# Folding the 64-wide last block of a ternary feed-forward network into full 128-wide products

**Profile.** How to read it: one execution, slowest core, us unless ns; L and a number is a source line. 1 busy time by engine, 2 the same in 40 slices (tenths; PEclk the granted TensorE clock), 3 DMA queues, 4 the chain that set the end, 5 groups by cost and what they waited for, 6 DMA issues and landing times.

```text
span 332.2 us, 9138 instructions
## 1 busy us (share of the span) xinstructions
PE 303.8 (91%) x3810; PEld 199.2 (60%) x3810; DVE 246.8 (74%) x586; ACT 174.2 (52%) x322; POOL 43.9 (13%) x67
## 2 busy tenths in 40 slices
PE   0799999999999997899978999998999999998996
PEld 0376687878888886796435455555555534444454
DVE  5964477787878769687998955577888856889662
ACT  1148966474757572665532654443655564726440
POOL 4000031010101010104000053893000000000000
PEclk9999999999999999999999999999999999999999
DMA  6990000000000000000000000000000000000002
GB/s 196 333 360 27 2 4 3 2 4 2 5 2 4 2 2 2 4 3 3 2 0 0 3 0 1 2 0 4 1 3 4 1 4 1 2 0 0 12 22 95
DMA packets 7136, 9.27 MB, mean 28 GB/s; under 512 B 1221, under 2 KB 5957, under 8 KB 7097
## 3 DMA queue, kind: packets, MB, share of 16 engines
q1 hardware_dynamic: 7096, 8.70, 8.0%
HBM read 7.59 MB, written 1.05 MB: 26 GB/s over the span
## 4 chain that ended last, share of the span: by engine, by line
PE 64%; DVE 20%; ACT 10%; issue 4%; DMA 1%; SPq 0%; DVEq 0%; ACTq 0%
PE bank L399 10%; PE bank L666 8%; PE bank L556 7%; PE bank L648 6%; PE bank L568 5%; PE bank L678 5%; PE bank L608 4%; PE bank L431 3%; PE bank L344 2%; PE bank L697 2%; ACT scratch L836 2%; PE bank L390 2%; PE bank L358 2%; PE bank L469 2%; DVE scratch L1320 2%
## 5 line engine op out<-in xcount | busy, mean ns | idle before, releaser
L1395 DVE TENSOR_REDUCE nmx<-bank 128x4 f32<-128x1024 f32 x32 | 37.6, 1213 | 13.9 <-PE bank L648 13.7
L1002 ACT ACTIVATE scratch<-bank 128x512 f32<-128x512 f32 x64 | 33.6, 599 | 24.1 <-PE bank L666 24.1
L556 PE MATMUL bank<-xnT,W 128*128 128x512 f16 (+1 forms) x192 | 43.9, 380 | 2.4 <-DVE scratch L1320 1.7
L556 PEld LDWEIGHTS bank<-xnT,W 128*128 128x128 f16 (+1 forms) x192 | 18.1, 100 | 26.1 <-issue 6.2
L399 PE MATMUL bank<-xnT,Wq 128*128 128x128 f32 x256 | 31.8, 279 | 2.0 <-DVE scratch L1236 2.0
L399 PEld LDWEIGHTS bank<-xnT,Wk 128*128 128x128 f32 x256 | 30.9, 196 | 3.1 <-ACT scratch L863 1.8
L399 PE MATMUL bank<-xnT,Wk 128*128 128x128 f32 x256 | 32.0, 280 | 0.7 <-ACT scratch L863 0.7
L666 PE MATMUL bank<-region 32*128 32x512 f32 x128 | 31.8, 631 | 0.8 <-ACT region L976 0.8
L399 PEld LDWEIGHTS bank<-xnT,Wq 128*128 128x128 f32 x256 | 30.0, 192 | 4.0 <-DVE scratch L1236 3.5
L927 ACT ACTIVATE scratch<-bank 128x512 f32<-128x512 f32 (+1 forms) x24 | 14.3, 594 | 27.0 <-PE bank L556 27.0
L568 PE MATMUL bank<-W,region 128*128 128x256 f16 x192 | 25.0, 273 | 2.3 <-DVE Xe L1333 1.6
(11 more groups left out here) (152 smaller groups left out, 536.2 us busy)
## 6 DMA issues: line engine op xcount, KB each, us to landing
Wk<-in_wk SPq DMA_DIRECT2D x1, 1024.0 KB, 7.2
Wq<-in_wq SPq DMA_DIRECT2D x1, 1024.0 KB, 7.3
out<-Xe SPq DMA_DIRECT2D x8, 128.0 KB, 1.7
region<-in_w1t SPq DMA_DIRECT2D x1, 704.0 KB, 8.5
region<-in_w2t SPq DMA_DIRECT2D x1, 704.0 KB, 9.4
region<-in_w3t SPq DMA_DIRECT2D x1, 640.0 KB, 9.1
Xe<-in_x SPq DMA_DIRECT2D x4, 128.0 KB, 2.2
Xe<-in_x SPq DMA_DIRECT2D x1, 512.0 KB, 4.2
```

What stands on the lines that cost most here:

```text
L556: last = nc.tensor.matmul(bank[0:r, up_bank(g) + j, :], w[:, k, m * P:m * P + r], xp[:, k, c * HT:(c + 1) * HT], start=(k == 0 and part == ...
L1002: nc.scalar.activation(prob[:, u % SLOTS, s % 2, :], bank[:, SCORE_BANKS[s], :], ACT.Exp, scale=HD ** -0.5).then_inc(sems["prob_in"], 1)
L1395: nc.vector.tensor_reduce(to[:, 2 * pair:2 * pair + 2, half, :], bank[:, b0:b0 + 2, :].rearrange("p j (i k) -> p j i k", i=2), AX_X, ALU.m ...
```

**Old kernel.**

| What | Value |
|---|---|
| Median of 3 runs | 333.7 us (333.69 to 334.25) |
| Profiled execution: time, span | 334.0 us, 332.2 us |
| PE busy | 303.8 us (91%) |
| DVE busy | 246.8 us (74%) |
| ACT busy | 174.2 us (52%) |
| Up products (L556) | 192, 43.9 us busy |
| Down products (L568) | 192, 25.0 us busy |
| First network's ups and downs | about 154 to 201 us from the span's start |
| Second network's ups and downs | about 291 to 330 us |
| Last load of ternary weights: issue start; longest landing of the four | 14.6 us; 10.6 us |

**Task.**

```python
def _quantize(w):
    gamma = jnp.mean(jnp.abs(w))
    return jnp.clip(jnp.round(w / (gamma + EPS)), -1.0, 1.0)
...
x1 = _bitlinear(x, w1)              # w1, w2: 704 x 256
x2 = _bitlinear(x, w2)
hidden = jax.nn.sigmoid(x1) * x2
return _bitlinear(hidden, w3)       # w3: 256 x 704
...
x = x + _L0_attn_a_ref(_layernorm(x, axis=-1), ...)
x = x + _L0_ffn_ref(_layernorm(x, axis=-1), w1, w2, w3)
x = x + _L0_attn_b_ref(_layernorm(x, axis=-1), ...)
x = x + _L0_ffn_ref(_layernorm(x, axis=-1), w1, w2, w3)
```

**Patch.** The two up weights stand side by side in one tile `Wu`, the second with its 64-column last block first. The last 64 columns of w1 and of w2 are then neighbours, and one group of 4 products gives both, w1's in rows 0 to 63 of the bank and w2's in rows 64 to 127. The elementwise steps of a last block work on rows 64 to 127, and `low` writes rows 0 to 63 of `hTh`, so high and low part are stacked in 128 rows; the last 64 rows of w3 are loaded twice, and one down product replaces two. Loading, summing and quantising address the new layout. In the part of `weights_below` and `quantise` that is left out, the same two VectorE instructions work on the new views, the last part on 128 rows in place of 64.

```diff
--- before.py
+++ after.py
@@ -91,8 +91,7 @@
         hTl = region[:, HID:2 * HID].bitcast(F16).rearrange("p (m t) -> p m t", m=FT)
         qT = region[:, 2 * HID:2 * HID + QB * NTOK].rearrange("p (r t) -> p r t", r=QB)
         kT = region[:, 2 * HID + QB * NTOK:].rearrange("p (r t) -> p r t", r=KB)
-        W1 = sb("W1", [P, KC, F], F16)
-        W2 = sb("W2", [P, KC, F], F16)
+        Wu = sb("Wu", [P, KC, 2 * F], F16)
         W3 = sb("W3", [P, FT, D], F16)
         Wqkv = sb("Wqkv", [P, KC, QK + VH * HD])
         Wob = sb("Wob", [P, KC, D])
@@ -239,14 +238,20 @@
         x_v = x.rearrange("b (t p) d -> p (b t) d", p=P)
         out_v = out.rearrange("b (t p) d -> p (b t) d", p=P)
         FULL = (FT - 1) * P
-        raw_parts = ((raw1, W1, P, 0, KC * F), (raw2, W2, P, 0, KC * F),
-                     (raw3, W3, P, 0, (FT - 1) * D), (raw3, W3, F - FULL, (FT - 1) * D, FT * D))
+        TAIL = F - FULL
+        raw_parts = ((raw1[:, :, :], Wu[:, :, 0:F]), (raw2[:, :, :], Wu[:, :, F:2 * F]),
+                     (raw3[:, 0:FT - 1, :], W3[:, 0:FT - 1, :]), (raw3[:, FT - 1:, :], W3[:, FT - 1:, :]))
+
+        def like(flat, raw):
+
+            return flat[:, 0:raw.shape[1] * raw.shape[2]].rearrange("p (k n) -> p k n", k=raw.shape[1])
 
         Y_BANK, O_BANK, U_BANK = [7] * NT, [7] * NT, [6] * NT
         Y_BANK[NT - 3], O_BANK[NT - 1], U_BANK[NT - 1] = 6, 0, 1
 
         def rows_of(m):
-            return min(P, F - m * P)
+
+            return slice(0, P) if m < FT - 1 else slice(TAIL, P)
 
         UNITS = B * VH
         PAIRS = VH
@@ -314,9 +319,11 @@
             sp.dma_start(lnw[:, :], ln_w.partition_broadcast(P)).then_inc(w_gla, 16)
             sp.dma_start(lnb[:, :], ln_b.partition_broadcast(P)).then_inc(w_gla, 16)
             sp.dma_start(raw1, chunks(w1t)).then_inc(w_ffn, 16)
-            sp.dma_start(raw2, chunks(w2t)).then_inc(w_ffn, 16)
+            sp.dma_start(raw2[:, :, TAIL:], chunks(w2t[:, 0:FULL])).then_inc(w_ffn, 16)
+            sp.dma_start(raw2[:, :, 0:TAIL], chunks(w2t[:, FULL:])).then_inc(w_ffn, 16)
             sp.dma_start(raw3[:, 0:FT - 1, :], chunks(w3t[0:FULL, :])).then_inc(w_ffn, 16)
-            sp.dma_start(raw3[0:F - FULL, FT - 1, :], w3t[FULL:F, :]).then_inc(w_ffn, 16)
+            for half in (slice(0, TAIL), slice(TAIL, P)):
+                sp.dma_start(raw3[half, FT - 1, :], w3t[FULL:F, :]).then_inc(w_ffn, 16)
             for w, a, b in ((bwq, 0, QH * HD), (bwk, QH * HD, QK), (bwv, QK, QK + VH * HD)):
                 sp.dma_start(Wqkv[:, :, a:b], chunks(w)).then_inc(w_att, 16)
             for j in range(4):
@@ -546,15 +553,15 @@
             def up(s, g):
 
                 c, m = g // FT, g % FT
-                r = rows_of(m)
                 pe.wait_ge(sems[f"xl_in{s}"], KC * (c + 1))
                 if g >= 2:
                     pe.wait_ge(sems[f"hid_in{s}"], g - 1)
-                for j, w in enumerate((W1, W2)):
+                firsts = (m * P, F + TAIL + m * P) if m < FT - 1 else (FULL,)
+                for j, a in enumerate(firsts):
                     for k in range(KC):
                         for part, xp in enumerate((xh, xl)):
-                            last = nc.tensor.matmul(bank[0:r, up_bank(g) + j, :],
-                                                    w[:, k, m * P:m * P + r], xp[:, k, c * HT:(c + 1) * HT],
+                            last = nc.tensor.matmul(bank[:, up_bank(g) + j, :], Wu[:, k, a:a + P],
+                                                    xp[:, k, c * HT:(c + 1) * HT],
                                                     start=(k == 0 and part == 0), stop=(k == KC - 1 and part == 1))
                 last.then_inc(sems[f"up_ps{s}"], 1)
 
@@ -562,12 +569,10 @@
                 if blocks[0] == 0 and t >= 2:
                     pe.wait_ge(sems[f"res_in{s}"], t - 1)
                 for m in blocks:
-                    r = rows_of(m)
                     pe.wait_ge(sems[f"hl_in{s}"], FT * (t // HTT) + m + 1)
-                    for part, hp in enumerate((hTh, hTl)):
-                        last = nc.tensor.matmul(bank[:, 6 + t % 2, 0:D], hp[0:r, m, t * P:(t + 1) * P],
-                                                W3[0:r, m, :], start=(m == 0 and part == 0),
-                                                stop=(m == FT - 1 and part == 1))
+                    for part, hp in enumerate((hTh, hTl) if m < FT - 1 else (hTh,)):
+                        last = nc.tensor.matmul(bank[:, 6 + t % 2, 0:D], hp[:, m, t * P:(t + 1) * P],
+                                                W3[:, m, :], start=(m == 0 and part == 0), stop=(m == FT - 1))
                 if blocks[-1] < FT - 1:
                     return
                 last.then_inc(sems[f"down_ps{s}"], 1)
@@ -891,12 +896,13 @@
                     gate_y(n - 1)
                 if n == 0:
 
-                    act.wait_ge(w_ffn, 64)
-                    for j, (raw, _w, rows, a, b) in enumerate(raw_parts):
+                    act.wait_ge(w_ffn, 96)
+                    for j, (raw, _w) in enumerate(raw_parts):
                         if j:
                             act.wait_ge(summed, j)
-                        nc.scalar.activation(junk[0:rows, 0:b - a], raw.rearrange("p k n -> p (k n)")[0:rows, a:b],
-                                             ACT.Abs, accum_out=asum[0:rows, j:j + 1]).then_inc(summed, 1)
+                        rows = TAIL if j == len(raw_parts) - 1 else P
+                        nc.scalar.activation(like(junk, raw)[0:rows], raw[0:rows], ACT.Abs,
+                                             accum_out=asum[0:rows, j:j + 1]).then_inc(summed, 1)
 
             def sigmoid_y(n):
                 act.wait_ge(sems["z_in"], n + 1)
@@ -924,13 +930,14 @@
                 act.wait_ge(sems[f"up_ps{s}"], g + 1)
                 if g >= 2:
                     act.wait_ge(sems[f"hid_in{s}"], g - 1)
-                nc.scalar.activation(sg[0:r, g % 2, :], bank[0:r, up_bank(g), :], ACT.Sigmoid,
+                gate_rows = slice(0, r.stop - r.start)
+                nc.scalar.activation(sg[r, g % 2, :], bank[gate_rows, up_bank(g), :], ACT.Sigmoid,
                                      scale=1.0 / XS).then_inc(sems[f"sig_in{s}"], 1)
 
             def high(s, g):
                 c, m, r = g // FT, g % FT, rows_of(g % FT)
                 act.wait_ge(sems[f"hid_in{s}"], g + 1)
-                nc.scalar.activation(hTh[0:r, m, c * HT:(c + 1) * HT], hf[0:r, g % 2, :],
+                nc.scalar.activation(hTh[r, m, c * HT:(c + 1) * HT], hf[r, g % 2, :],
                                      ACT.Copy).then_inc(sems[f"hh_in{s}"], 1)
 
             turned_y(NT - 2)
...
@@ -1318,14 +1322,15 @@
                 if g >= 2:
                     dve.wait_ge(sems[f"hl_in{s}"], g - 1)
                 nc.vector.scalar_tensor_tensor(
-                    out=hf[0:r, g % 2, :], in0=bank[0:r, up_bank(g) + 1, :], scalar=HS / XS,
-                    in1=sg[0:r, g % 2, :], op0=ALU.mult, op1=ALU.mult).then_inc(sems[f"hid_in{s}"], 1)
+                    out=hf[r, g % 2, :], in0=bank[r, up_bank(g) + (g % FT < FT - 1), :], scalar=HS / XS,
+                    in1=sg[r, g % 2, :], op0=ALU.mult, op1=ALU.mult).then_inc(sems[f"hid_in{s}"], 1)
 
             def low(s, g):
                 c, m, r = g // FT, g % FT, rows_of(g % FT)
                 dve.wait_ge(sems[f"hh_in{s}"], g + 1)
                 tok = slice(c * HT, (c + 1) * HT)
-                nc.vector.tensor_tensor(hTl[0:r, m, tok], hf[0:r, g % 2, :], hTh[0:r, m, tok],
+                to = hTl[r, m, tok] if m < FT - 1 else hTh[0:TAIL, m, tok]
+                nc.vector.tensor_tensor(to, hf[r, g % 2, :], hTh[r, m, tok],
                                         ALU.subtract).then_inc(sems[f"hl_in{s}"], 1)
 
             def residual(s, t):
```

More of the change, by code:

```diff
@@ L1181, in weights_below @@
             def weights_below(j):
-                raw, _w, rows, a, b = raw_parts[j]
-                r = raw.rearrange("p k n -> p (k n)")[0:rows, a:b]
+                raw, _w = raw_parts[j]
                 k = min(j, 2)
@@ L1187, in weights_below @@
                     dve.wait_ge(ternary, j)
-                nc.vector.tensor_scalar(qtmp[0:rows, 0:b - a], r, thr[0:rows, 3 + k:4 + k], None,
+                nc.vector.tensor_scalar(like(qtmp, raw), raw, thr[:, 3 + k:4 + k], None,
                                         ALU.is_lt).then_inc(below, 1)
             def quantise(j):
-                raw, w, rows, a, b = raw_parts[j]
-                r = raw.rearrange("p k n -> p (k n)")[0:rows, a:b]
-                q = w[:, :, :].rearrange("p k n -> p (k n)")[0:rows, a:b]
+                raw, w = raw_parts[j]
                 k = min(j, 2)
                 dve.wait_ge(below, j + 1)
-                nc.vector.scalar_tensor_tensor(out=q, in0=r, scalar=thr[0:rows, k:k + 1], in1=qtmp[0:rows, 0:b - a],
+                nc.vector.scalar_tensor_tensor(out=w, in0=raw, scalar=thr[:, k:k + 1], in1=like(qtmp, raw),
```

**Estimate beforehand.** TensorE, or a hand-over between TensorE, ScalarE and VectorE, was taken to set the time. Savings of 1.7 us in the second network and 0.85 us in the first, all told 2.5 us, gave 331.2 us, range 330.3 to 332.4.

**Effect.** The kernel now needs 1.1% less time.

| | before | after |
|---|---|---|
| Median | 333.98 us (333.69 to 334.74, 4 runs) | 330.31 us (329.86 to 330.96, 4 runs) |
| Ratio of after to before | | 0.9888, 95% interval 0.9862 to 0.9914 |
| Profiled execution: time, span | 334.0 us, 332.2 us | 330.96 us, 329.1 us |
| PE busy | 303.8 us | 295.9 us |
| Up products | 192, 43.9 us busy | 176, 40.3 us busy |

What follows compares the result with a forecast made beforehand.

Steps and rivals of the forecast that it cites:

- the price of what a token tile loses in the down products: One of 12 down products goes in each of 16 token tiles, priced at 6.13/48 = 0.13 us each.
- the elementwise work had been said to keep its length: Elementwise steps of both networks: no change in length, as the free sizes stay.
- the last up block gives its time whole in the second network and about half in the first: Last tail block of each network: 0.95 us whole in the second, about 0.5 us in the first, where qkv awaits ScalarE.
- the other up block of the second network gives nothing: First tail block (start 304.73): saves nothing, as TensorE waits for VectorE's xnT until 306.81 anyway.
- tiles 2 and 3 of the second network give nothing: Down tiles run while block 11's elementwise chain lasts, so they save nothing.
- tiles 0, 1 and 4 to 7 of the second network lie on the path: Second network's down tiles: tiles 0 and 1 give 0.26 us, tiles 4 to 7 give 0.52 us.
- In the first network, tiles 4 to 7: First network's down tiles 4 to 7: up to 0.5 us saved, of which VectorE's work may keep 0.1 to 0.2.
- The limit that was named: VectorE's own work per tile in the first network's tiles 4 to 7, said to keep 0.1 to 0.2 us.
- nothing saved ahead of the second half's start (179.95 us) counts: First network's first half: VectorE is the limit and the second half starts on its xnT, so earlier savings are lost.
- the added weight transfers are hidden: Weight loading: two more transfers in smaller pieces, landing about 10 us before their first reader at 35.8 us.
- The way to a slower kernel that had been named: Second up weight's row-split load lands over 10 us later, ScalarE waits in gated attention: 335 us; slower at chance 0.03.

Runs made afterwards that it cites:

- the down fold alone: Changed kernel with the last up block kept as two groups of 4 products, both at rows 64 to 127 of their banks: 331.98 us, ratio 0.9941.

**Why the prediction was wrong.**

Forecast were 2.5 us and 331.2 us; the kernel gained 3.7 us and took 330.31 us. The direction held, but as a ratio the result, 0.989, lies beyond the best case of the range (330.3/333.7 = 0.990). The step that failed is the price of what a token tile loses in the down products. It had been put at 0.13 us (6.13/48), the average of a stretch in which 40 products were on 128 rows and 8 on 64. A tile in fact fell from 1.51 to 1.20 us, by 0.31 us. A second step failed the other way: the elementwise work had been said to keep its length, and with the last block on rows 64 to 127 it cost 0.63 us.

The main cause of the gain is that the two 64-row products of each tile are gone, and with them the pauses at which TensorE changed between weights on 128 and on 64 rows. With a twelfth product put back on all 128 rows a tile took 1.31 us, and the kernel 331.12 us. With the same twelve products, two of them on 64 rows, it took 1.51 us, and the kernel 333.45 us. With only eleven products, one of them on 64 rows, it took 1.40 us. So a tile pays about 0.20 us for going to 64 rows and back, whether one or two products are there, and 0.11 us for the product itself. The profile before the change also shows the place: the weight loads stand idle for 0.21 us ("issue") ahead of the two 64-row loads and again ahead of the full one behind them. The forecast spread this over all products. The Trainium skill, "TensorEngine Tiling (Array Packing)", Key Properties, says that changing the tiling mode drains the TensorE. If going from 128 to 64 rows is such a change, the tile times agree with it; that the pause is a drain was not shown by any run.

The gain put together from single differences, in us from the first 64x64 products (about 24 us) to the last residual. "Neither fold" has the layout and the rows 64 to 127 of the changed kernel, but 8 up and 12 down products as before; "up fold" has 4 up products and 12 down products, two on 64 rows:

| Part | Kernels compared | us |
|---|---|---|
| Last block moved to rows 64 to 127 | before to neither fold | +0.63 |
| Last up block in 4 products, not 8 | neither fold to up fold | -1.51 |
| No switch to 64 rows and back in the down tiles | up fold to twelve full products | -2.12 |
| One down product fewer | twelve full products to after | -0.70 |
| Sum | before to after | -3.70 |

Each line rests on one profile of either kernel. As medians the same steps are +0.9, -1.4, -2.3 and -0.8 us, between 333.98, 334.86, 333.45, 331.12 and 330.31 us.

In these terms the forecast had 1.45 us for the up products (1.51 measured), about 1.1 us for the down products (2.82 measured) and nothing for the move to rows 64 to 127 (0.63 us lost). The down products were short by 1.7 us, and that the total missed by only 1.2 us is luck: the loss that was left out hid part of it.

Point by point:

- That the last up block gives its time whole in the second network and about half in the first (forecast 0.95 and 0.5 us) was right for TensorE's own time. In the second network it went from 1.85 to 0.86 us. But the elementwise chain behind it, up to down tile 4, grew from 3.18 to 3.47 us, so with the up fold alone only 0.69 us reached the end (38.46 to 37.77 us from the network's first up block to the last residual). In the first network, from the start of the second half's ups to the start of `qkv`, the attention's products behind them, 11.55 us became 11.13 us, and `qkv` now waits 0.49 us for ScalarE's copy. With the up fold as the only difference, the last block on rows 64 to 127 in both kernels, it gave 0.87 us in the second network and 0.45 us in the first, and 0.14 us more in the elementwise stretch ahead of down tile 2, which the forecast did not have.
- That the other up block of the second network gives nothing was right: the wait for xnT behind it grew from 0.17 to 1.15 us, and the time from the network's first up block to that point stayed at 15.58 us (291.23 to 306.81 before, 290.60 to 306.18 after).
- That tiles 2 and 3 of the second network give nothing was right: TensorE's wait for the residual behind them is 0.91 us now.
- That tiles 0, 1 and 4 to 7 of the second network lie on the path was right, but they were priced at 0.78 us. With both folds the kernel is 1.79 us faster there than with the up fold alone, 0.30 us a tile.
- In the first network, tiles 4 to 7 gave 0.71 us by the same comparison; up to 0.5 us had been forecast, of which VectorE was to keep 0.1 to 0.2. Four tiles at 0.31 us would be 1.24 us, so VectorE's work per tile kept 0.5 us. The limit that was named is real, and the price hid how much it would hold back.
- That nothing saved ahead of the second half's start (179.95 us) counts came out right by luck. From the first state update of the last attention tile to that start it is 25.85 us before and 25.79 us after, but of two parts that changed: the elementwise stretch grew by 0.30 us, and the stretch with down tile 2 and the turning of the next half fell from 4.62 to 4.26 us. It stayed at 4.63 us with the up fold alone, so it is the down products that count there.
- That the elementwise work keeps its length was wrong. The stretch ahead of down tile 2 grew from 21.23 to 21.53 us in the changed kernel. With neither fold but the last block on rows 64 to 127 it grew too, to 21.67 us, and that kernel took 334.86 us, 0.26% more than before (0.13% to 0.40%). A sigmoid that reads and writes the same rows did not mend it (21.69 us with the down fold alone).
- That the added weight transfers are hidden was right: from 24 to 154 us, where the weights are summed and quantised, the kernel took 130.36 us before and 130.38 us after. The way to a slower kernel that had been named, a late load that ScalarE waits for, did not happen.

**What to carry to other kernels.**

Where a few products with fewer contraction rows stand in a run of full ones, price them from the start of the full product ahead to the start of the one behind, not from the average: here two 64-row products cost 0.42 us of a 1.51 us tile, and one full product in their place costs 0.11 us. Stacking two half blocks on 128 rows saves the switch, 0.20 us a tile, as well as a product. Products that use only 64 columns can be put in opposite column halves. Here this gave nearly all that folding their weights gave: 302.33 us against 302.25 us with the fold and 303.89 us with both groups in one half, from the first 64x64 products to the last residual, without weights of two blocks having to lie side by side. And where an elementwise step on rows 64 to 127 stands among steps on rows from 0 on, allow for 0.1 us more at each change.

**What the runs showed of the hardware that was not expected.**

- Eight products of 64 columns and 512 moving columns took 1.84 us with both groups of four in one column half, and 0.99 us with the groups in opposite halves, 1.86 times as fast, though the second group stands behind all four of the first in the program. The Trainium skill, "TensorE: Matmul & The Clock Gate", Part 3, says that small matmuls placed in different tiles of the array run concurrently; these two runs agree.
- A change from 128 to 64 weight rows and back cost a run of products 0.20 us, with one or with two products on 64 rows (tiles of 1.20 us with eleven full products, 1.31 with twelve full, 1.40 with one on 64 rows and 1.51 with two). A change of the weights' column count costs about the same. With both groups of the last up block in one column half, its first product of 64 columns started 0.20 us after the last down product, where full ones are 0.11 us apart, the second 0.24 us after it, and the next down product 0.31 us after the last, where 0.22 us lie between up products: together 0.21 us. So of the 0.99 us that the folded last up block saved, about 0.1 us is such a change and not products.
- An elementwise instruction on rows 64 to 127 between instructions on rows from 0 on let the next one start 0.12 to 0.13 us later than the same on rows 0 to 63 (VectorE 0.73 against 0.61 us, ScalarE 0.61 against 0.48 us). The Trainium skill, "VectorE: DVE Perf Modes", section "Two Vector instructions with no wait between them", gives a rule for VectorE: an instruction whose operands start in another group of 32 rows than the last one's is held until the earlier ones have finished. VectorE's gaps agree with it: the next instruction started 0.04 us after the end of the one on rows 64 to 127, and 0.07 us before the end of the one on rows 0 to 63. That the rule's mechanism is at work was not tested by itself, and for ScalarE only the gap is shown.
- The first key products of the attention (32 of them, from about 19.4 us on) took 4.36 us in the profiled execution of before and 5.06 us in that of after, with no line that differs between the kernels. The first of them start 0.21 us apart in both, and from 20.9 us (before) and 22.2 us (after) on mostly 0.11 us apart. The trace's record of the granted clock begins with 1.00 at 20.75 and 22.11 us; the 1.00 that the profile prints for the time ahead of it rests on no record. In four further traces that have a record it begins between 20.95 and 21.58 us, and the products speed up within 0.2 us of that too. Twice the distance is also what the down products of the case below showed at 0.50 of the clock (0.21 against 0.11 us). So TensorE very likely ran at the lower level, 1.2 GHz, until then. When the full clock comes moves single executions by up to 0.8 us; why it comes earlier or later stays open.
- With a tile of eleven products, one on 64 rows, six of ten executions had a mean granted clock of 0.983 to 0.989 and took about 2.5 us more than the other four. Its profiled execution had 0.50 (1.2 GHz) from 174.9 to 181.7 us; TensorE had started its last product at 173.5 us and started the next at 175.65 us. The changed kernel idles there as well, between products started at 173.9 and 176.2 us, and was profiled at 1.0; why this one fell and that one did not stays open.
